# Moving image loads and block clearing from SyncE's queue to ScalarE's

### Which function is being tuned?

```python
x = x + relu(conv3x3(group_norm(x), binary_kernel))     # NHWC, 'SAME'
t = x.reshape(32, 56 * 56, 64)
t = t + attention(layer_norm(t))     # 8 heads; softmax of K over positions, of Q over a head's 8 channels
n = layer_norm(t)
top_w, top_i = top_k(n @ Wg + bg, 2)                     # 8 experts
for e in range(8):
    t += w_dense[:, e] * (gelu(n @ W1[e] + b1[e]) @ W2[e] + b2[e])
```

### What does the change do?

ScalarE issues the loads of `raw` and `x_tok` and the clearing of each pair's new blocks, as steps of its own list; the first loads of the program and the clearing of the first blocks stay with SyncE and signal a semaphore of their own. In ScalarE's list the first raw load of a turn stands ahead of the clearing, where in SyncE's list it stood behind it.

```diff
-    ("clear", ((),), 0, dict(sp=(67, 1.07))),
+    ("clear", ((),), 0, dict(act=(67, 1.07))),
     ("tx", GROUPS_OF_ROWS, 0, dict(pe=(36.9, 8.85), act=(32.1, 9.13))),
-    ("raw_free", ((0, 0), (0, 1), (1, 0), (1, 1)), 0, dict(sp=(96.1, 35.39))),
+    ("raw_free", ((0, 0), (0, 1), (1, 0), (1, 1)), 0, dict(act=(64, 30))),
...
-    ("tok", ((),), 1, dict(sp=(-86.6, 3.41))),
+    ("tok", ((),), 1, dict(act=(-86.6, 3.41))),
...
         @block.sync
         def _(sp):
...
+            sp.wait_ge(S["consts_dve"], 1)
+            load_raw(sp, 0, 0, 0)
+            load_raw(sp, 0, 0, 1)
+            sp.wait_ge(S["consts_pool"], POOL_CONSTS)
+            load_tok(sp, 0)
+            clear(sp, 0, CLASSES, "first_cleared")
+            clear(sp, NO_BLOCK, 1, "first_cleared")
 
             def pre(n, name, *a):
...
+                pass
...
-                    pool.wait_ge(*at("cleared", n, 16 * 3))
+                    pool.wait_ge(S["first_cleared"], 32)
+                    pool.wait_ge(*at("cleared", n, 16))
...
+                elif name == "clear":
+                    if isinstance(n, int) and n == 0:
+                        act.wait_ge(S["consts_pool"], POOL_CONSTS)
+                    clear(act, n * OPENED + CLASSES, OPENED)
+                elif name == "tok" and not (isinstance(n, int) and n == 0):
+                    for free in all_drained(n, *((-1, ("out", b)) for b in range(NB - BANKS, NB))):
+                        act.wait_ge(*free)
+                        act.sem_inc(S["loading"], 1)
+                    load_tok(act, n)
+                elif name == "raw_free":
+                    i, part = a
+                    if i == 0 or not isinstance(n, int) or n + 1 < PAIRS:
+                        act.wait_ge(*filled(n, "tx", i, 3 if part == 0 else 6))
+                        act.sem_inc(S["loading"], 1)
+                        load_raw(act, n + i, 1 - i, part)
```

More of the change, by code:

```diff
@@ L295, in build_program @@
                  "qmul_pool ctx_dve "
-                 "xn_act loading gate_dve ids_pool gate_act sorting cleared scattered0 scattered1 scattered2 scattered3 "
+                 "xn_act loading gate_dve ids_pool gate_act sorting cleared first_cleared scattered0 scattered1 scattered2 scattered3 "
                  "scattered4 scattered5 scattered6 queue_end "
@@ L417, in turn_block, with row, clear, load_raw @@
             return (n - FIRST_TURN) * (PER_TURN // RING)
+        def row(n):
+            return n if isinstance(n, int) else bass.ds(n, 1)
+        def clear(eng, first, blocks, cleared="cleared"):
+            if isinstance(first, int):
+                dst = rows[first * BLK:(first + blocks) * BLK, :]
+            else:
+                dst = rows[bass.ds(first * BLK, blocks * BLK), :]
+            eng.dma_start(dst.rearrange("(k p) w -> p k w", p=128),
+                          filler[:, :].unsqueeze(1).to_broadcast([128, blocks * BT, RW])).then_inc(S[cleared], 16)
+        def load_raw(eng, n, i, part):
+            src = xp[row(n), i]
+            if not isinstance(n, int):
+                src = src.rearrange("o m -> (o m)")
+            r = slice(16 * part, min(16 * part + 16, TR))
+            body = src.rearrange("(q r c) -> q r c", q=TQ, r=TR)
+            loaded = S[f"raw_loaded{i}{part}"]
+            eng.dma_start(raw[0:TQ, r, 64:128], body[:, r]).then_inc(loaded, 16)
+            eng.dma_start(raw[2:TQ, r, 0:64], body[0:TQ - 2, r]).then_inc(loaded, 16)
+        def load_tok(eng, n):
+            src = xp[row(n)]
+            if not isinstance(n, int):
+                src = src.rearrange("o i m -> (o i) m")
+            src = src.rearrange("i (p j c) -> (i p) j c", p=64, c=C)
+            eng.dma_start(x_tok[:, :, :], src).then_inc(S["x_loaded"], 16)
         block = ctx.enter_context(nc.Block())
@@ L422, in _ @@
         def _(sp):
-            def row(n):
-                return n if isinstance(n, int) else bass.ds(n, 1)
-            def pre(n, name, *a):
[L427 to L472, removed]
+            sp.wait_ge(S["consts_dve"], 1)
[3 more added lines that the diff above has]
+            load_tok(sp, 0)
```

### What does the profiler show before the change?

How to read it: one execution, slowest core, us unless ns; L and a number is a source line. 1 busy time by engine, 2 the same in 40 slices (tenths; PEclk the granted TensorE clock), 3 DMA queues, 4 the chain that set the end, 5 groups by cost and what they waited for, 6 DMA issues and landing times.

```text
span 4024.2 us, 61142 instructions
## 1 busy us (share of the span) xinstructions
PE 3085.4 (77%) x16882; PEld 1594.4 (40%) x16882; DVE 2246.4 (56%) x5060; ACT 1929.5 (48%) x3212; POOL 1875.9 (47%) x1837
## 2 busy tenths in 40 slices
PE   1787687887888979697979797978788865776776
PEld 1454455444444434343434343444444421222222
DVE  2467768675766666667575656657577641111111
ACT  1324244364646554555545464646464543544554
POOL 0005234163736464555555454637374755444444
PEclk9888787899999989898989898989999887888988
DMA  9222422424243342525151515252422222222222
GB/s 223 45 52 65 100 68 60 107 70 120 71 112 82 91 104 69 123 65 126 48 140 54 137 56 133 60 120 69 115 60 76 67 70 70 74 79 74 68 61 62
DMA packets 521518, 346.68 MB, mean 86 GB/s; under 512 B 254845, under 2 KB 465284, under 8 KB 519168
## 3 DMA queue, kind: packets, MB, share of 16 engines
q1 hardware_dynamic: 458368, 261.68, 27.2%
q0 software_dynamic: 53760, 78.84, 5.9%
q10 hardware_dynamic: 9088, 2.47, 0.3%
HBM read 198.94 MB, written 147.47 MB: 86 GB/s over the span
## 4 chain that ended last, share of the span: by engine, by line
PE 41%; DVE 18%; issue 12%; DMA 10%; ACT 8%; SPq 5%; POOL 5%; DVEq 0%; POOLq 0%; ACTq 0%
PE psum L799 9%; PE psum L887 7%; PE psum L896 5%; POOL out L599 3%; PE psum L864 3%; DMA raw<-in_x 3%; SPq L464 3%; DMA xb<-rows 3%; DMA out<-o_sb,xb 3%; PE psum L841 3%; PE psum L822 3%; ACT xpad L665 3%; PE psum L912 2%; PE psum L857 2%; PE psum L809 2%
## 5 line engine op out<-in xcount | busy, mean ns | idle before, releaser
L599 POOL DMA_INDIRECT out<-o_sb,xb x896 | 945.4, 1055 | 1286.3 <-DVE o_sb L1329 1004.7
L591 POOL DMA_INDIRECT rows<-R,place_at x784 | 790.3, 1008 | 525.4 <-issue 506.8
L736 ACT ACTIVATE h_sb<-psum,w2b 128x512 f32<-128x512 f32 x896 | 567.0, 684 | 299.3 <-PE psum L887 295.9
L887 PE MATMUL psum<-xts,w1b 64*128 64x512 f32 x1792 | 585.4, 734 | 117.3 <-ACT h_sb L736 89.4
L1323 DVE TENSOR_TENSOR y_w<-psum,xb 128x512 f32<-128x512 f32 x224 | 154.2, 688 | 865.4 <-PE psum L912 864.1
L896 PE MATMUL psum<-h_sb,w2b 128*64 128x512 f32 x1792 | 531.7, 675 | 69.4 <-ACT h_sb L736 69.4
L799 PE MATMUL psum<-xpad,conv_w 128*64 128x448 f32 x2688 | 544.7, 556 | 24.8 <-DVE R L1306 17.2
L786 PE MATMUL psum<-ident,raw 112*128 112x112 f32 x896 | 141.1, 313 | 279.8 <-DMA raw<-in_x 245.7
L905 PE MATMUL psum<-ident,xb 128*128 128x128 f32 x900 | 158.1, 303 | 217.7 <-DMA xb<-rows 212.6
L799 PEld LDWEIGHTS psum<-xpad,conv_w 128*64 128x64 f32 x2688 | 188.6, 139 | 340.0 <-issue 317.5
L690 ACT COPY xpad<-psum 128x448 f32<-128x448 f32 x224 | 137.5, 641 | 350.0 <-PE psum L786 348.9
(11 more groups left out here) (217 smaller groups left out, 4816.6 us busy)
## 6 DMA issues: line engine op xcount, KB each, us to landing
xb<-rows SPq DMA_DIRECT2D x226, 264.0 KB, 2.7
rows<-filler SPq DMA_DIRECT2D x16, 3432.0 KB, 17.2
w2b<-w2x SPq DMA_DIRECT2D x452, 65.0 KB
w1b<-w1x SPq DMA_DIRECT2D x452, 64.2 KB
x_tok<-in_x SPq DMA_DIRECT2D x16, 1568.0 KB, 7.5
raw<-in_x SPq DMA_DIRECT2D x32, 448.0 KB
out<-o_sb,xb POOLq DMA_INDIRECT x896
raw<-in_x SPq DMA_DIRECT2D x32, 440.0 KB
```

Source lines behind the costliest of these rows:

```text
L591: pool.indirect_dma_start(rows[:, :], bass.IndirectOffsetOnAxis(ap=place_at[:, j:j + 1], axis=0), R[:, j, :], None) \
L599: pool.indirect_dma_start(out_rows, bass.IndirectOffsetOnAxis(ap=xb[:, i, t, COL_ID:COL_ID + 1].bitcast(U32), axis=0), o_sb[:, i % 2, t, : ...
L736: act.activation(h_sb[:, i % 2, e, q, :], psum[:, HB0 + e, :], ACT.Gelu, bias=w2b[:, i, e, 2 * C + q:2 * C + q + 1]).then_inc(S["h_ready"], 1)
L887: ins = pe.matmul(psum[:, HB0 + e, :], w1b[h, i, 128 * q:128 * q + 128], xts[h, i % 2, :], start=True, stop=True)
```

### What were the times without the change?

| | |
|---|---|
| time, median of 3 (lowest to highest) | 4031.86 us (4019.47 to 4032.64) |
| profiled execution: time, span | 4025.93 us, 4024.2 us |
| TensorE matmuls busy | 3085.4 us (77%) |
| VectorE busy | 2246.4 us (56%) |
| ScalarE busy | 1929.5 us (48%) |
| GpSimd busy | 1875.9 us (47%) |
| chain that ended last, by engine | PE 41%, DVE 18%, issue 12%, DMA 10%, ACT 8%, SPq 5%, POOL 5% |
| `rows<-filler` on SyncE's queue | 3432.0 KB each, 17.2 us from issue to landing |
| `x_tok<-in_x` on SyncE's queue | 1568.0 KB each, 7.5 us |
| `xb<-rows` on SyncE's queue | 264.0 KB each, 2.7 us |

### What was predicted before the run?

TensorE was taken to carry most of the chain, waiting once a turn for raw data; 160 us back less 64 us lost leaves a gain of 96 us, likeliest 3,940 us, range 3,865 to 4,030.

### Faster or slower?

The edit cost 1.7% of the run time.

The changed kernel takes 4088.51 us against 4019.93 us of the kernel before, 8 runs each: ratio 1.017, 95% interval 1.0154 to 1.0185. It is slower by 1.7%. The profiled execution of the changed kernel took 4098.17 us.

The account below looks back on a forecast made before the run.

Parts of the forecast that it names:

- the late raw load held TensorE: Transposes, once a turn: TensorE waits 18.31 us for the second image's raw load, issued behind the clearing; such waits total 245.7 us.
- 10 back: Same wait: issued ahead of the clearing, data are there at about 1836 us, returning some 10 of 18.3 us a turn.
- 16 turns: Whole run: the 10 us gained in the turn shown was taken for each of 16 turns, 160 us.
- the price of a held ScalarE: ScalarE's issues and its hold at the second half's raw load: 4 us a turn lost on the path, 64 us.
- The other way: ScalarE held 14 us a turn, TensorE out of banks: gain of 10 becomes loss of 4, 4,096 us; slower 0.15.

### Why was the prediction wrong?

**The main cause.** Each turn ScalarE issued a raw load right behind a clearing of 3,432 KB on its own queue. The issue took 12.7 and then 3.2 us, and ScalarE did no copy and no GELU for 13.2 us of it. TensorE stood 11.3 us for ScalarE's copy into `xts`, the transposed tokens of the experts' blocks. In the nine steady turns (6 to 14, counted from 0, all with blocks) that took back what the earlier raw load gave: TensorE's waits for raw images fell by 109 us, and those for `xts` rose by 96. In the turns before them, of which 1 to 4 have no blocks yet, the earlier load gave nothing, and 63 of the 72 us between the two traces were lost. The same transfers in the same order of raw loads and clearing, but issued by SyncE, took 0.984 of the time before (0.9825 to 0.9858), where the change took 1.017 (1.0154 to 1.0185). Issuing from ScalarE thus costs 0.033 of the time before, some 130 us, and the order by itself gains. With the one load behind the clearing given back to SyncE the kernel went from 4088.5 to 3982.5 us, and the nine steady turns from 1,922 to 1,846. With everything on ScalarE but the clearing later in its list, behind the normalising and away from every raw load, it took 3907.5 us.

**Right: the late raw load held TensorE, and the new order repairs it.** The wait in a steady turn fell from about 16.5 us (18.3 in the turn shown) to 4.0 to 4.9. The forecast was 10 back, from 9 to 10 us between the issue's end and TensorE's restart. But 1836.5 us is the end of the first of the load's two transfers; the second's issue ended at 1839.8, 6.6 us before the restart, and the changed kernel shows 6.3. This fits the 12 us that came back in place of 10.

**Wrong: 16 turns were counted at the steady turn's wait.** The forecast took 10 us from each of 16 turns, 160 us. In turns 1 to 5 of the kernel before, TensorE waited only 4.4 to 6.6 us, because SyncE, free of blocks' loads, had issued the clearing some 45 to 65 us ahead. There was nothing to gain, and the new order, on either engine, puts the clearing between the two raw loads of these turns. With the order alone changed, turn 6 began 37 us later than before, and TensorE waited 15 us for the second half in turn 4. With the whole change it began 63 us later, and in each of turns 2 to 4 TensorE waited some 12 us for a held `xpad` copy and then 4.5 for data. A turn picked from the middle of the run wasn't the run.

**Wrong: the price of a held ScalarE.** The forecast saw that the second raw load meets the clearing, and read off SyncE's hold of 13.9 us, but charged 4 us a turn on two grounds: ScalarE is busy only 48%, and the transposes wait for that half anyway. ScalarE stood idle 13.2 us at that load and 4.4 at the clearing, and most of it reached the path: over the nine steady turns the changed kernel took 1,922 us and the same order on SyncE 1,811, so 12 us a turn in place of 4. In those turns the transposes were not what TensorE lacked; it lacked `xts`, of the experts' blocks that run through the same engines between the transposes. Its waits for that copy went from 3.0 to 118.5 us in all. The busy share says how much an engine does, not how long it may be away at a given place.

**The other way came true in time and nearly in mechanism.** The forecast named it: ScalarE held the full 14 us, 4,096 us. Measured: 4,088.5. It said that TensorE would run out of banks because of GELUs and copies; it was one copy of the blocks' work, and in turns 2 to 4 one of the convolution's. But the loss was wrongly spread: a net 4 us in each turn, where 63 us were lost before turn 6 and some 11 in the nine turns behind it. That the totals agree, 64 us forecast and 68.6 measured, is in good part luck.

**What the queue holds, and what comes late on any queue.** Two costs lie on top of each other. The long hold belongs to the queue: behind the clearing on the same queue the raw issue took 12.7 us on ScalarE and 12.0 on SyncE, and 0.35 us on SyncE while the clearing was on ScalarE's queue. The other queue isn't without effect, though: with the clearing given back to SyncE, and 7 us ahead, ScalarE's raw issues in a steady turn still took 4.2 and 4.9 us, against 0.7 and 1.6 with the clearing out of the way. Late data come on either queue: with the clearing alone moved to ScalarE, no issue was held in the steady turns and TensorE still waited 10.7 us for raw data that had left at the same moment, against 4.9 where they had left first. From that moment to TensorE's restart, 1414 to 1428 us, the DMA share was 1.02, so the 16 DMA engines were full. The Trainium skill, "DMA: Bandwidth & Descriptors", "Issuing engines are not separate DMA queues", says that transfers of all issuing engines run on the same 16 DMA engines and interleave. The trace agrees: moving the clearing to the other queue left 10.7 us of the 16.5. The same section says that issuing from several engines saves only the sequencer's time to start a transfer, "which is usually small relative to the DMA itself". Here it was not small: 15.8 us to issue one raw load behind the clearing, where TensorE restarted 6.3 us after the issue of an unhindered one.

**What stays open.** Turns 1 to 4 are slower with the whole change (165 to 172 us) than with the order alone (163 to 170); how much of that is ScalarE's hold and how much its other issues was not measured. The clearing late in SyncE's list, with the raw loads on SyncE too, was not run, so whether ScalarE's issues that are not held cost anything is open, and so is whether ScalarE needs to issue anything at all for the fastest time. What in a queue makes an issue take 12 us was not tried either, nor why TensorE was busy 21 us longer.

### What carries over to other kernels?

Before an engine that computes is given transfers, look at what stands ahead of each on its own queue: here a short load right behind a transfer of 3.4 MB stopped the whole engine, and the hold could be read in the trace of before as the duration of that issue on the old queue (13.9 us there, 15.8 after). Charge it in full to the engine that takes it over, whatever its busy share, if other engines need it within that time. Look at the first turns as well as one from the middle before multiplying. Where order and engine can be changed apart, try the order alone first; here it gave 1.6%. And a large transfer that nobody waits for soon belongs where no urgent load follows: with the new order and that together the kernel gained 2.7%, even with ScalarE issuing.

### What did the runs show of the hardware?

- An issue's duration depends above all on what stands ahead on its own queue. The first transfer of a half-image load took 0.35 us to issue with nothing just ahead, 1.63 behind another raw load, 11 to 13 right behind the clearing, and 4.92 behind another raw load while the clearing ran on the other queue.
- The clearing's own issue took 0.40 us when nothing had just left on its queue, and 2.7 to 3.5 when a raw load had, on ScalarE, in the steady turns.
- The clearing took 17.2 us to land before, with raw loads only behind it, 17.5 when moved away from them, 21.7 in the change, with one raw load ahead and one behind on its own queue, and 24.6 with the one behind moved to the other queue.
